# Alternating the parts of two layers of neighbouring tiles in a compressed interaction network

**Trace summary.** One profiled execution on the slowest core, in us unless ns is written; L12 is line 12 of the kernel. 1 busy time (PEld: TensorE's weight loads), 2 busy tenths in 40 slices (PEclk: granted clock), 3 DMA queues, 4 the chain that ended last, 5 costly groups with the idle time before them and its releaser, 6 DMA issues.

```text
span 362.6 us, 4928 instructions; the slowest of 8 cores (356.9 to 362.6 us)
## 1 busy us (share of the span) xinstructions
PE 322.8 (89%) x1201; PEld 217.2 (60%) x1201; DVE 288.7 (80%) x298; ACT 235.2 (65%) x342; POOL 260.1 (72%) x181
## 2 busy tenths in 40 slices
PE   0047199799999999999999999999999998899997
PEld 0034187566566656665666566566656665568786
DVE  0403388898989999999999999999999997975800
ACT  0420458955986599659956995699479946954711
POOL 3777168799889988998998888696848473853410
PEclk9995579999999999999999999999999999899995
DMA  5876798499489749983995767456731600000000
GB/s 152 250 163 116 156 182 178 73 171 212 84 159 202 155 76 216 179 176 80 214 207 91 155 147 151 98 130 147 146 84 33 142 3 0 2 0 4 0 0 2
DMA packets 23569, 42.89 MB, mean 118 GB/s; under 512 B 15829, under 2 KB 18094, under 8 KB 21698
## 3 DMA queue, kind: packets, MB, share of 16 engines
q1 hardware_dynamic: 19166, 37.51, 51.0%
q10 hardware_dynamic: 1815, 4.40, 4.2%
q0 software_dynamic: 2560, 0.66, 2.4%
HBM read 41.85 MB, written 0.97 MB: 118 GB/s over the span
## 4 chain that ended last, share of the span: by engine, by line
PE 81%; ACT 6%; another core or an unknown queue 4%; issue 3%; DMA 3%; ACTq 1%; POOL 1%; DVE 0%; SPq 0%; DVEq 0%; POOLq 0%
PE bank L722 32%; PE bank L711 29%; PE bank L699 14%; ACT bank L845 3%; PE bank L745 3%; DMA embedding_rows<-in_tables,table_row 2%; PE bank L758 2%; ACT z_hi_pool L823 1%; POOL embedding_rows L471 1%; DMA ids_and_starts<-in_ids_and_starts 1%; ACTq L457 1%; ACT z_hi_own L823 0%; ACT w_hi L405 0%; DMA x_rows<-embedding_rows 0%
## 5 line engine op out<-in xcount | busy, mean ns | idle before, releaser
L389 POOL TENSOR_TENSOR z_lo_pool<-z_pool,z_hi_pool 128x1024 fp32r<-128x1024 f32 (+4 forms) x96 | 181.9, 1901 | 56.0 <-ACT z_hi_pool L823 48.1
L722 PE MATMUL bank<-z_full,w_full 128*128 128x512 f32 (+6 forms) x318 | 133.2, 555 | 0.0
L823 ACT ACTIVATE z_hi_pool<-z_pool 128x1024 fp32r<-128x1024 f32 (+4 forms) x98 | 82.7, 860 | 55.0 <-DVE z_pool L622 52.5
L845 ACT ACTIVATE bank<-bank,biases 32x512 f32<-32x512 f32 (+1 forms) x134 | 80.1, 598 | 31.9 <-PE bank L699 14.4
L471 POOL DMA_INDIRECT embedding_rows<-in_tables,table_row x80 | 77.6, 970 | 26.1 <-issue 12.5
L722 PEld LDWEIGHTS bank<-z_full,w_full 128*128 128x128 f32 (+3 forms) x318 | 60.5, 193 | 45.2 <-issue 40.3
L622 DVE TENSOR_TENSOR z_pool<-x_wide,bank 128x1024 f32<-128x1024 f32 (+2 forms) x90 | 83.6, 953 | 4.0 <-ACT bank L845 2.6
L711 PE MATMUL bank<-z_hi_pool,w_hi 128*128 128x512 f32 (+5 forms) x169 | 72.0, 430 | 3.8 <-ACT z_hi_pool L823 3.5
L622 DVE TENSOR_TENSOR z_full<-x_wide,bank 128x1536 f32<-128x1536 f32 (+5 forms) x45 | 70.6, 1570 | 0.7 <-PE bank L722 0.7
L711 PE MATMUL bank<-z_hi_pool,w_lo 128*128 128x512 f32 (+5 forms) x169 | 62.7, 375 | 0.0
L699 PE MATMUL bank<-z_lo_pool,w_hi 128*128 128x512 f32 (+5 forms) x169 | 60.9, 429 | 0.5 <-POOL z_lo_pool L389 0.3
(11 more groups left out here) (39 smaller groups left out, 162.0 us busy)
## 6 DMA issues: line engine op xcount, KB each, us to landing
x_wide<-x_rows SPq DMA_DIRECT2D x28, 640.0 KB
x_pairs<-x_rows SPq DMA_DIRECT2D x21, 390.0 KB
x_pairs<-x_rows SPq DMA_DIRECT2D x21, 156.0 KB
x_base<-x_rows SPq DMA_DIRECT2D x21, 78.0 KB
embedding_rows<-in_tables,table_row POOLq DMA_INDIRECT x80, 7.1
x_wide<-x_rows SPq DMA_DIRECT2D x4, 320.0 KB
top<-in_Wt SPq DMA_DIRECT2D x2, 512.0 KB
x_pairs<-x_rows SPq DMA_DIRECT2D x5, 195.0 KB
```

Of the source, the lines that this page charges most:

```text
L389: eng.tensor_tensor(lo[r], z_of(kind, n)[r, m, cols], hi[r].bitcast(F32), ALU.subtract).then_inc(lo_made[kind], 1)
L722: ins = nc.tensor.matmul(acc[:, cols], w_of, z_full[r, n % FULL_RING, c - c0, cols], start=(c == 0), stop=(final and c == c1 - 1))
L823: nc.scalar.activation(z_hi[kind][r, n % HI_RING[kind], m, 0:COLS[j]], z_of(kind, n)[r, m, 0:COLS[j]], ACT.Copy).then_inc(hi_made[kind], 1)
L845: nc.scalar.activation(h[q * QUARTER:(q + 1) * QUARTER, cols], acc[src, cols], ACT.Relu, bias=bias[src]).then_inc(done, 1)
```

**Timings so far.**

| | before |
|---|---|
| time, median of 3 runs | 364.06 us (363.79 to 368.08) |
| time of the profiled execution | 364.21 us |
| its span (slowest core; all 8: 356.9 to 362.6) | 362.6 us |
| TensorE busy | 322.8 us (89%) |
| VectorE busy | 288.7 us (80%) |
| GpSimd busy | 260.1 us (72%) |
| ScalarE busy | 235.2 us (65%) |

**Task.**

```python
e = jnp.stack([tbl_0[ids[:, 0]], ..., tbl_38[ids[:, 38]]], axis=1)     # (2048, 39, 16)
def _L0_rec_ref(x, W0, W1, W2, b0, b1, b2):
    h, outs = x, []
    for i, S in enumerate([128, 128, 128]):
        Wr = Ws[i].reshape(39, h.shape[1], S)
        out = relu(jnp.einsum('bfd,bgd,fgs->bsd', x, h, Wr) + bs[i][None, :, None])
        if i != 2:
            h, direct = (out[:, :64], out[:, 64:])
        else:
            direct = out
        outs.append(direct)
    return jnp.sum(jnp.concatenate(outs, axis=1), axis=-1)              # (2048, 256)
z = _L0_rec_ref(e, ...)
h = jnp.concatenate([z, dense_ctx], axis=1)
h = jnp.maximum(h @ W_top1 + b_top1, 0.0)
h = jnp.maximum(h @ W_top2 + b_top2, 0.0)
y = h @ W_top3
```

**Modification.** In the round of tile 0 alone, the order becomes: layer 1 of tile 0; unit 0 of tile 1's layer 0; units 0 to 5 of tile 0's layer 2 (its first 10 chunks, those of the A copies); units 1 and 2 of tile 1's layer 0; units 6 to 9 of tile 0's layer 2. Unit 0 of layer 0 is the "pool" unit of two chunks, unit 1 is "own" with two chunks and unit 2 "full" with three. VectorE, ScalarE and TensorE all follow this order; GpSimd's sequence of low parts and gathers stays. The quarter copies of tile 1's h1 on ScalarE, eight before among the last four roundings of layer 2, now come three after the sixth rounding and five after the seventh. TensorE finishes the low parts of each part of a layer before it goes to the next part.

```diff
+FIRST_LATE_FINISH = ((("h2", 4),), (("h2", 5),), (("h2", 6),), (("h2", 7),),
+                     (), (("h1", 0), ("h1", 1), ("h1", 2)), (("h1", 3), ("h1", 4), ("h1", 5), ("h1", 6), ("h1", 7)))
...
+def split_after(u):
+    return min(v for v in split_units(2) if v >= u)
...
+A_UNITS = [c1 for _, _, c1 in units(2)].index(X_SLOTS) + 1
+SPLIT_ROUND = ((1, range(len(PLAN[1]))), (0, range(1)), (2, range(A_UNITS)),
+               (0, range(1, len(PLAN[0]))), (2, range(A_UNITS, len(PLAN[2]))))
+SPLIT_ORDER = [(l, u) for l, some in SPLIT_ROUND for u in some]
...
+def round_order(j):
+
+    return ORDER if j else SPLIT_ORDER
...
-def contractions(layer):
+def some_units(layer, some):
+    return [unit for unit in units(layer) if some is None or unit[0] in some]
+
+
+def contractions(layer, some=None):
 
     order, owed = [], []
-    for u, _, _ in units(layer):
+    for u, _, _ in some_units(layer, some):
...
-                if j < LAST:
+                if j == 0:
+                    dve.wait_ge(first_pairs_loaded, 16 * PAIR_GROUPS * 2)
+                    dve.wait_ge(x_again_made, 2)
+                    owed = products(1, 0, owed, SPLIT_ROUND[1][1])
+                elif j < LAST:
...
-                owed = products(j, 2)
+                if j == 0:
+                    owed = products(0, 2, None, SPLIT_ROUND[2][1])
+                    if owed:
+                        make_lo(dve, *owed)
+                    owed = products(1, 0, None, SPLIT_ROUND[3][1])
+                    owed = products(0, 2, owed, SPLIT_ROUND[4][1])
+                else:
+                    owed = products(j, 2)
...
-                    contract(j + 1, 0, acc0)
+                    contract(j + 1, 0, acc0, some=None if j else SPLIT_ROUND[1][1])
...
                     wait_weights(pe, [2])
+                    contract(0, 2, acc2, some=SPLIT_ROUND[2][1])
+                    contract(1, 0, acc0, some=SPLIT_ROUND[3][1])
...
-                contract(j, 2, acc2, between=(lambda: top_layer2(0)) if j == LAST else None)
+                contract(j, 2, acc2, between=(lambda: top_layer2(0)) if j == LAST else None,
+                         some=None if j else SPLIT_ROUND[4][1])
...
                 if j < LAST:
                     for u in split_units(0):
-                        round_z(j + 1, 0, u)
+                        if j or u in SPLIT_ROUND[1][1]:
+                            round_z(j + 1, 0, u)
                 for step in range(FINISHES_AT_ONCE):
                     finish(j, 1, step)
                 for i, u in enumerate(split_units(2)):
+                    if j == 0 and u == split_after(A_UNITS):
+                        for v in split_units(0):
+                            if v in SPLIT_ROUND[3][1]:
+                                round_z(1, 0, v)
                     round_z(j, 2, u)
-                    for what, step in LATE_FINISH[i]:
+                    for what, step in (LATE_FINISH if j else FIRST_LATE_FINISH)[i]:
```

More of the change, by code:

```diff
@@ L193, in unit_no @@
         j -= 1
-    n = count(kind, ORDER_FIRST) + j * count(kind, ORDER) + count(kind, ORDER[:ORDER.index((layer, u))])
+    order = round_order(j)
+    n = count(kind, ORDER_FIRST) + j * count(kind, ORDER) + count(kind, order[:order.index((layer, u))])
     if j == LAST and layer == 2:
@@ L487, in _ @@
             for j in range(TILES):
-                los = [(l, u) for l, u in ORDER if kind_of(l, u) == "pool" and not (l == 0 and j == LAST)]
+                los = [(l, u) for l, u in round_order(j) if kind_of(l, u) == "pool" and not (l == 0 and j == LAST)]
                 if j + AHEAD < TILES:
@@ L580, in _, with products @@
                 wide_weights_lo(nc.vector, 1, piece)
-            def products(j, layer, owed=None):
+            def products(j, layer, owed=None, some=None):
                 r = slice(0, P if layer else PAIR_ROWS)
                 p = plan_at(j, layer)
-                for u, c0, c1 in units(p):
+                for u, c0, c1 in some_units(p, some):
                     if layer == 0 and c0 == first_pairs(j):
@@ L682, in _, with contract @@
         def _(pe):
-            def contract(j, layer, acc, between=None):
+            def contract(j, layer, acc, between=None, some=None):
                 cols = slice(0, COLS[j])
@@ L727, in contract @@
                 steps = {"full": whole, "hi": with_hi, "lo": with_lo}
-                order = contractions(p)
+                order, last = contractions(p, some), contractions(p)[-1]
                 for i, (part, u) in enumerate(order):
@@ L731, in contract @@
                         between()
-                    steps[part](*units(p)[u], final=((part, u) == order[-1]))
+                    steps[part](*units(p)[u], final=((part, u) == last))
             def top_layer1(part):
```

**Effect.** Run time went up by 1.3%.

| | before | after |
|---|---|---|
| time, median of 5 runs | 364.23 us (363.79 to 368.08) | 369.17 us (367.7 to 371.18) |
| ratio after to before | | 1.0134, 95% interval 1.0092 to 1.0176 |
| time of the profiled execution | 364.21 us | 367.7 us |
| its span | 362.6 us | 366.2 us |
| TensorE busy | 322.8 us | 321.9 us |

The change costs 4.9 us. In the profiled execution after, the cores of one die ended later than those of the other, so what follows compares single cores stage by stage, not the spans of dies. The slowest core before (core 2) and the slowest after (core 1) can be laid side by side: tile 1's layer 0 starts on TensorE at 55.11 and at 55.12 us.

A forecast was written before the change was run, and what follows sets the result against it. TensorE was taken as the bound, carrying any delay of tile 1's layer 1 to the end. That layer's GpSimd unit coming +4 us later, less 1 us for gaps closing later, gave 367.0 us, range 362.4 to 369.8 us.

The forecast's parts named there:

- The wait for layer 0's low part: TensorE, after the high part of tile 1's first layer 0 unit: a new gap of some 1.8 us, until 57.88 us.
- Its fourth low part: GpSimd's low part for the fourth unit of layer 2's first part: ends near 65.0 us, as before.
- the rest of layer 0: Tile 1's layer 0 after its first unit, behind layer 2's first part: an estimated 3.6 us, ending near 69.0 us.
- The late copies of h1: ScalarE's copies behind layer 2's last roundings, five at 0.66 us each: hold TensorE some 2 us before tile 1's first rounding.
- the sum, +4 us less 1 us: Delay of tile 1's layer 1 on TensorE, +4 us, with 1 us taken off for gaps that close later.
- Tile 1's first GpSimd unit: In tile 1's layer 1 on TensorE: comes near 76.5 us instead of 72.58.
- the last part of layer 2: On TensorE behind the rest of layer 0: takes 4.1 us and ends near 73.1 us.
- the 1 us to be won back later: The 1 us taken off the +4 us, for gaps that close later.
- the forecast 2.8 us: The whole kernel's predicted loss: 367.0 us, against 364.23 us measured before.
- The rival put forward: Layer 0's rest fills TensorE; gaps of 2 to 3 us between 65 and 73 us vanish: about 361.5 us; no own chance.

**Why the prediction was right in direction and range, and where its sum was short.**

The prediction was 367.0 us, from 362.4 to 369.8. Measured was 369.17 us.

**The main cause.** The change makes the kernel slower because TensorE stands idle more often while it does tile 1's layer 0 and tile 0's layer 2. From the slowest core before (core 2) to the slowest after (core 1), the recorded gaps in these two layers grow from 0.83 to 5.51 us, and the layers take 20.98 us instead of 15.68. Layer 0 used to be one block of 5.5 us of TensorE work that asked nothing of tile 0, and it covered the time in which ScalarE copied h2 and GpSimd made its low parts. Only its first unit stands ahead of layer 2 now; TensorE is through with its high parts in 1.2 us and waits 1.80 us for the low part. The rest of layer 0 comes late, so that all eight copies of tile 1's h1 come late as well, which is 2.00 us of waiting. Behind these gaps TensorE's clock falls, and tile 1's layer 1 takes another 1.4 us.

**The wait for layer 0's low part**, forecast at 1.8 us, was 1.80 us. With two units of layer 0 ahead of layer 2 instead of one, it was 0.61 us on the one core where the second load of x_pairs was there in time. The kernel then took 371.82 us, since on the other seven cores VectorE waited for that load again.

**GpSimd's pace sets much of layer 2's first part.** Its fourth low part was forecast to end near 65.0 us and the rest of layer 0 near 69.0; they ended at 64.65 and 69.19 us. With the gathers between the low parts held back, the two layers took 19.79 us instead of 20.98 on one core and 19.8 to 20.1 on the others, though five of the eight cores lost that again behind them, at a lower clock.

**The late copies of h1** were to hold TensorE about 2 us ahead of tile 1's first rounding: 2.00 us. With three of the eight copies and layer 0's direct half moved behind that rounding, the gap was 0.31 us, but new ones of 0.87, 0.59 and 0.56 us opened in layer 1, and the kernel took 368.06 us, 1.0074 of before. With the late copies in the old order it took 366.17 us, 1.0026 of before with an interval that holds 1. So they are a part of the loss and not the whole.

**The step that was short** is the sum, +4 us less 1 us. Tile 1's first GpSimd unit (a unit whose low part GpSimd makes) was put near 76.5 us on TensorE and came at 77.89, 5.3 us later than before. About 1.0 us of the missing 1.4 us is the last part of layer 2: it was put at 4.1 us, to end near 73.1 us, and it took 4.9 us and ended near 74.1. Some 0.4 us of that are waits (0.30 us for the last low part, and 0.1 us for the last GpSimd unit, which came at 72.13 us, right behind a rounding that ScalarE did after three of the late copies, from 71.37 to 71.98 us); the rest is work, which the estimate had too small. The other 0.4 us is the way from tile 1's first rounded unit to its GpSimd unit, which took 1.79 us before and after (70.79 to 72.58, and 76.10 to 77.89 us), with ScalarE's direct half of 0.69 us in it; the sum had left 1.4 us for it.

It left out the clock as well. On all eight cores after, the stretch from the start of tile 1's layer 1 to tile 2's layer 0 took 17.7 to 18.6 us; before, it took 16.5 us on six cores and 17.95 on the two that showed a low clock there. In the changed kernel's core 0 the granted clock was 0.50 from 78 to 80 us, the lower level of 1.2 GHz, after TensorE had been idle for 2.01 and 1.09 us; passes of 512 columns took 0.63 us instead of 0.40. The Trainium skill, page "TensorE: Matmul & The Clock Gate", Part 1, says that the engine's clock is gated to half by default and that activity releases it; this trace agrees, with 0.50 behind the gaps and 1.00 from 100 us on. And the 1 us to be won back later was not there: core 1 after was 6.69 us behind core 2 before at tile 2's layer 0 and still 6.24 at tile 8's (303.38 and 309.62 us), 0.4 us less.

So a core like core 2 lost more than twice the forecast 2.8 us, and 364.23 us with 6.24 us added would be 370.5 us, outside the range. That 369.17 us lies inside it is luck in part.

**Why the measured 4.9 us is less than 6.7 us.** The 6.7 us compare two different cores. On core 1 itself, the stretch from the start of tile 1's layer 0 to tile 2's layer 0 grew from 34.67 to 38.88 us, by 4.2 us, and on core 3 from 33.73 to 39.60 us, by 5.9 us. Before, these two already ran tile 1's layer 1 at the low clock (0.66 from 75 to 80 us on core 1), and core 1 waited 0.8 us for x_pairs; so part of what the change costs they had paid. In 15 of 16 further executions of the kernel before, one of these two cores ended last. In the profiled one core 2 ended 0.1 us behind core 1, since it lost time elsewhere: it needed 56.9 us from tile 8's layer 0 to its last matmul, at a granted clock of 0.83 from 310 to 320 and 0.69 from 350 to 362 us, where core 0 needed 53.4. The measured 4.9 us lie between 4.2 and 5.9. That cores 1 and 3 are at the low clock in every execution of the kernel before is not shown, as only one was profiled.

The rival put forward, that the rest of layer 0 fills TensorE between 65 and 73 us, came true in that stretch alone: core 1 after has no recorded gap there, where core 2 before had 0.52, 0.31 and 1.09 us. But gaps of 1.80, 0.76 and 0.65 us stood ahead of it and of 0.30, 2.00 and 1.09 us behind it. What the prediction did not see is that before, five cores waited 0.8 to 5.7 us for the second x_pairs load, and after, none. But no core gains by it: over the same stretch core 4, which had waited longest, took 38.94 us before and 39.45 after, and cores 5, 6 and 7 took 2.8, 2.5 and 4.4 us more.

**What to carry to other kernels.**

A block of work that waits for nothing is a cover; before it is cut, measure the longest chain that runs behind it (here 55.3 to 58.1 us, from the end of layer 1 to the first low part), and count what is left in front against it (here 1.2 us). When a wait is to be removed, look at which cores have it: here in the profile before it stood on cores that mostly weren't the last (with only the copies made late, it did strike the last one, by 3.1 us), and its removal was paid for by all. And when gaps on TensorE move together, price the passes behind them at the lower clock too: with only the copies of h1 made late, three gaps of about 1 us in a row cost 1.45 us more than themselves, on cores that had kept the full clock before.

**What the runs showed of the hardware that was not expected.**

TensorE's clock fell behind gaps of about 1 us. In the old order with the late copies of h1, it fell on all eight cores, behind gaps of about 1.1, 0.9 and 1.1 us on cores 0 to 2 and of 1.2 to 1.6 and 1.1 us on the others. In the kernel before, it fell behind gaps of 0.30 and 1.09 us on two cores, and stayed at 1.00 behind the same gaps on two others. In the changed order with three copies moved, gaps of 0.31, 0.87, 0.59 and 0.56 us brought no fall on seven of eight cores. From the start of tile 1's layer 1 to tile 2's layer 0, a core took 16.5 us at the full clock and 17.7 to 18.6 us after the change: the fall cost 1.2 to 2.1 us, beside 4.7 to 5.7 us of gaps ahead of that layer.
